# A decoder layer in fp16 pairs: another order of the query products, and the first scores of a head pair moved beside the value products

### What is the reference?

```python
# x: (2, 512, 1024); 32 heads of 128, blocks of 64 positions
qkv = silu(x @ qkv_w.T)                  # q, k, v of every head
# decayed linear attention, scanned over the blocks of each head:
scores = einsum('bhnd,bhmd->bhnm', cq, ck) * diag_decay
out = scores @ cv + (cq * q_decay) @ kv
kv = kv * block_decay + (ck * k_decay).T @ cv
attn = norm_w * rms_normalised(attn)     # over all heads
x = layernorm(x + (sigmoid(x @ gate_w.T) * attn) @ out_w.T)
x = layernorm(x + fake_quant(x) @ fake_quant(ctx))
x = layernorm(x + grouped_ffn(x[perm])[unperm])
```

### What does the change do?

Query products of the middle pairs (n = 1 to 14) are issued in the order 1, 2, 6, 7, 5, 4, 3 instead of 1, 7, 2, 6, 5, 4, 3. Output products 0 and 1 then stand after product 2, outputs 2 and 3 after product 7, and `u3` after product 7. The first scores of pair n are issued after product 4 of its value products, ahead of product 3, instead of at the start of the gate products of the next pair; for the first pair they stay where they were. The gate products of the first pair go 1, 2, 7, 6, 5, 4, 3, the split of x block 5 comes earlier, and one part of the first values comes earlier.

```diff
--- before.py
+++ after.py
@@ -632,15 +632,15 @@
             plan.part_v(v, part)
     plan.split_pair(0)
     x_sum("x_t3")
+    plan.x_split(5)
     plan.split_pair(2)
     for v in vs:
         plan.part_v(v, 2)
-    plan.x_split(5)
     x_sum("x_t2")
     plan.add("x_t4", split=plan.x_block[1])
     plan.tick("x_t4")
 
-    def product_pair(kind, n, slots):
+    def product_pair(kind, n, slots, order=(1, 7, 2, 6, 5, 4, 3)):
 
         def out(r):
             if kind == "v":
@@ -653,28 +653,22 @@
                 f()
 
         fill("start")
-        plan.product(1)
-        plan.seed()
-        fill("p1")
-        plan.product(7)
-        plan.copy_p7()
-        fill("p7")
-        plan.product(2)
-        out(0)
-        fill("p2")
-        plan.product(6)
-        plan.add_u3()
-        fill("p6")
-        plan.product(5)
-        plan.add_c22()
-        out(3)
-        fill("p5")
-        plan.product(4)
-        out(2)
-        fill("p4")
-        plan.product(3)
-        out(1)
-        fill("p3")
+        met = set()
+        for i in order:
+            fill(f"to{i}")
+            plan.product(i)
+            met.add(i)
+            if i == 1:
+                plan.seed()
+            elif i == 7:
+                plan.copy_p7()
+            elif i == 5:
+                plan.add_c22()
+            if i in (6, 7) and {6, 7} <= met:
+                plan.add_u3()
+            if i in (2, 5, 4, 3):
+                out({2: 0, 5: 3, 4: 2, 3: 1}[i])
+            fill(f"p{i}")
 
     for n in range(NG):
         first, last, stashing = n == 0, n == NG - 1, 0 < n <= B * KT // 2
@@ -702,13 +696,13 @@
 
         product_pair("gate", n, {
             "p1": [lambda: plan.x_split(4)],
-            "p7": [part(1), load_next, lambda: plan.x_split(6)],
-            "p6": [lambda: plan.part_v(vs[0], 3), gate(0), part(0), end_v(0, 0)],
+            "p2": [part(1), load_next, lambda: plan.x_split(6)],
+            "to6": [lambda: plan.part_v(vs[0], 3)],
+            "p6": [lambda: plan.part_v(vs[1], 3), gate(0), part(0), end_v(0, 0)],
             "p5": [gate(3), end_v(1, 0), part(1)],
             "p4": [gate(2), part(2)],
             "p3": [gate(1), lambda: plan.add("quant_consts")],
         } if first else {
-            "start": [] if n == 1 else [score(0)],
             "p1": ([score(0)] if n == 1 else []) + [part(0)],
             "p7": [attend(0), score(1)],
             "p2": [part(1)],
@@ -716,11 +710,11 @@
             "p5": [part(2)],
             "p4": [attend(2), score(3)],
             "p3": [gate(1), split_vo],
-        })
+        }, (1, 2, 7, 6, 5, 4, 3) if first else (1, 7, 2, 6, 5, 4, 3))
         gate_rest = [gate(3), gate(2)]
         product_pair("q", n, {
             "p7": [part(0)],
-            "p6": [lambda: plan.part_v(vs[1], 3), part(1)],
+            "p6": [part(1)],
             "p5": [end_v(0, 1)],
             "p4": [part(2)],
         } if first else {
@@ -731,11 +725,12 @@
             "p3": [value(1)],
         } if last else {
             "p1": [attend(3)] + gate_rest,
-            "p7": [part(0)] + out(0, 1),
-            "p6": out(2, 3) + [part(1)],
+            "p2": [part(0)] + out(0, 1),
+            "p6": [part(1)],
+            "p7": out(2, 3),
             "p5": out(4, 5),
             "p4": [part(2)],
-        })
+        }, (1, 2, 6, 7, 5, 4, 3) if not (first or last) else (1, 7, 2, 6, 5, 4, 3))
         if not first:
             plan.load_decay(n * GH)
             plan.load_decay(n * GH + 1)
@@ -758,6 +753,7 @@
                 "p2": [part(0)],
                 "p6": out(14, 15) + [part(1)],
                 "p5": [part(2)],
+                "p4": [lambda: plan.scores(n, UNITS[0])],
             })
```

### What did one profiled run look like?

The page is one execution under the profiler, slowest core; times in us unless marked ns, Lnnn a source line. Parts: engine busy times, 40 slices in busy tenths (PEclk is TensorE's granted clock), DMA queues, the critical chain, the costliest instruction groups (busy, mean ns, idle before and its releaser), DMA issues.

```text
span 2041.6 us, 25320 instructions
## 1 busy us (share of the span) xinstructions
PE 1890.1 (93%) x9330; PEld 895.2 (44%) x9337; DVE 1276.3 (63%) x1785; ACT 868.8 (43%) x1269; POOL 499.2 (24%) x410
## 2 busy tenths in 40 slices
PE   6989999999999999999999999999999999986895
PEld 4444444444444444444444444444444445543421
DVE  7566756666666666666665656565656656568633
ACT  5443534444344534344443434343444435414652
POOL 3222122221222221222212212112221112013354
PEclk9989999999999999999999999999999999998898
DMA  4112222231322222222311212121222112411311
GB/s 177 42 62 83 63 83 62 77 89 42 99 67 87 79 83 63 83 63 73 93 42 63 73 53 82 52 62 53 63 72 62 42 60 76 153 45 61 105 56 67
DMA packets 105306, 148.54 MB, mean 73 GB/s; under 512 B 62560, under 2 KB 70880, under 8 KB 104160
## 3 DMA queue, kind: packets, MB, share of 16 engines
q1 hardware_dynamic: 93728, 134.23, 20.8%
q0 software_dynamic: 2560, 8.39, 1.3%
q10 hardware_dynamic: 8896, 4.28, 0.7%
HBM read 119.63 MB, written 12.58 MB: 65 GB/s over the span
## 4 chain that ended last, share of the span: by engine, by line
PE 66%; DVE 15%; ACT 8%; issue 5%; POOL 3%; DMA 3%; SPq 0%; ACTq 0%; DVEq 0%; POOLq 0%
PE bank L1040 17%; PE bank L1063 13%; PE bank L1065 13%; PE bank L1064 13%; DVE bank L1428 2%; ACT w_pair L1212 2%; DVE w_pair L1329 2%; DVE w_vo L1329 2%; DMA raw_pair<-w_vt 2%; DVE scores_split L1329 2%; PE bank L1105 1%; PE bank L1107 1%; PE bank L1106 1%; DVE bank L1384 1%; PE bank L1182 1%
## 5 line engine op out<-in xcount | busy, mean ns | idle before, releaser
L1063 PE MATMUL bank<-x_blocks,w_pair 128*128 128x512 f16 x1736 | 667.6, 385 | 59.8 <-ACT gate_units L1238 45.5
L1064 PE MATMUL bank<-x_blocks,w_pair 128*128 128x512 f16 x1736 | 666.4, 384 | 0.0
L1065 PE MATMUL bank<-x_blocks,w_pair 128*128 128x512 f16 x1736 | 665.8, 384 | 0.0
L1040 PE MATMUL bank<-w_vo,gated_split 128*128 128x512 f16 x1440 | 330.6, 379 | 3.7 <-DVE scores_split L1329 3.7
L1537 POOL TENSOR_TENSOR sums_pair<-raw_pair 128x512 f32<-128x512 f32 x62 | 87.1, 1405 | 913.6 <-DVE w_pair L1329 667.9
L1063 PEld LDWEIGHTS bank<-x_blocks,w_pair 128*128 128x128 f16 x1736 | 171.5, 99 | 269.8 <-ACT gate_units L1238 47.9
L1065 PEld LDWEIGHTS bank<-x_blocks,w_pair 128*128 128x128 f16 x1736 | 171.7, 99 | 210.9 <-issue 10.9
L1064 PEld LDWEIGHTS bank<-x_blocks,w_pair 128*128 128x128 f16 x1736 | 171.6, 99 | 198.3 <-issue 8.3
L1329 DVE SCALAR_TENSOR_TENSOR w_pair<-raw_pair,w_pair 128x1024 f16<-128x1024 f32 x124 | 160.6, 1295 | 117.9 <-ACT w_pair L1212 117.9
L1040 PEld LDWEIGHTS bank<-w_vo,gated_split 128*128 128x128 f16 x1440 | 141.0, 98 | 174.3 <-DVE scores_split L1329 5.0
L1546 POOL TENSOR_TENSOR ssq<-ssq,sig 128x512 f32<-128x512 f32 x64 | 81.6, 1276 | 493.0 <-ACT sig L1263 493.0
(11 more groups left out here) (172 smaller groups left out, 2191.1 us busy)
## 6 DMA issues: line engine op xcount, KB each, us to landing
raw_pair<-w_qk SPq DMA_DIRECT2D x32, 1024.0 KB, 5.0
raw_pair<-w_gate SPq DMA_DIRECT2D x16, 1024.0 KB, 4.9
raw_pair<-w_out SPq DMA_DIRECT2D x16, 1024.0 KB, 4.9
raw_pair<-w_vt SPq DMA_DIRECT2D x14, 1024.0 KB, 4.8
decay_sb<-decay SPq DMA_DIRECT2D x32, 256.0 KB, 5.2
raw_pair<-ctx_in SPq DMA_DIRECT2D x8, 1024.0 KB, 4.9
acc<-x_t SPq DMA_DIRECT2D x4, 1024.0 KB, 11.5
ctx<-raw_pair SPq DMA_DIRECT2D x8, 512.0 KB, 2.8
```

The source lines that it names most:

```text
L1040: last = pe.matmul(out, a, b, start=m == 1, stop=m == n)
L1063: pe.matmul(bank[:, :], w_hi, x_hi, start=fresh and k == 0, stop=False, skip_group_check=not fresh)
L1064: pe.matmul(bank[:, :], w_hi, x_lo, start=False, stop=False, skip_group_check=not fresh)
L1065: mm = pe.matmul(bank[:, :], w_lo, x_hi, start=False, stop=k == QT - 1, skip_group_check=not fresh)
```

### How long did it take before?

| | before |
|---|---|
| median of 3 runs | 2046.71 us (2044.19 to 2052.72) |
| the profiled execution | 2043.44 us, span 2041.6 us |
| TensorE (PE) busy | 1890.1 us, 93% |
| VectorE (DVE) busy | 1276.3 us, 63% |
| ScalarE (ACT) busy | 868.8 us, 43% |
| GpSimd (POOL) busy | 499.2 us, 24% |
| granted TensorE clock, mean | 0.975 |

### What was expected?

The prediction took TensorE, busy 93% of the span, to set the time. Gains of 65 (wait and clock before product 7), 12 (scores) and 2 (start), less 2 for new waits, made 77: 2046.7 to 1970 us, 8 in 10 between 1957 and 1990.

### What happened to the run time?

Faster: a run takes 3.4% less time than it did.

The changed kernel takes 1979.28 us (median of 4 runs, 1974.67 to 1981.31) against 2047.05 us for the kernel before: a ratio of 0.9662, 95% interval 0.9636 to 0.9689, so 67.8 us less (64.8 less than 13 later runs of that kernel, median 2044.04 us). The profiled execution took 1979.36 us with a span of 1976.7; the mean granted clock rose from 0.975 to 0.986.

A forecast was written before the change was run, and what follows sets the result against it.

The forecast's parts named there:

- 3.24 us wait ahead of product 7: Query products: TensorE's wait for the bank the gate output holds, fourteen times, 45.5 us, was to go entirely.
- The lowered clock: Matmuls of product 7, after its wait: 1.4 us lost to a lower clock, 20 us in fourteen, all to be regained.
- The first attention product of a pair: Its 1.2 us wait behind the scores' chain on VectorE, thirteen times, 15.6 us: earlier scores were to save 12 us.
- Short new waits: Product 7 now stands right ahead of product 5, with its copy and the addition between: 2 us allowed for new waits.
- three stops per pair: In the long middle TensorE stops almost only in three places, once per pair of heads; the change acts on two.
- The 2 us at the start: Start of the kernel: the first pair's new order may save 2 us.
- The strongest counter-argument: Product 7's copy and the addition queue, product 5 waits over 3 us per pair, the clock falls again: about 2050 us.
- The scores' term: First attention product of a pair: scores starting one product (2.6 us) earlier were to save 12 us of 15.6.

### Why was the prediction right in its main step, and wrong in the smaller ones?

**The main cause.** The gain comes from the new order of the query products, which keeps TensorE supplied while ScalarE frees the bank that product 7 needs and a gate output still holds. With that order alone the kernel took 1979.6 us against 2044.0 for the kernel before, the same as with the full change (1979.3). The prediction said that the 3.24 us wait ahead of product 7, fourteen times, 45.5 us, would vanish. It did: the changed kernel has no such wait, since products 2 and 6 and two output products give TensorE 7.8 us of other work before product 7 asks for the bank (1006.77 to 1014.55 us in one pair, where the bank was free at 1009.98). Product 5, which now follows product 7 closely, does not stop either. Counted from start to start (each matmul's start to the next one's, beyond the step that it has at full clock), the waits were worth 47.8 us. One part stays open: the other order in the first pair of heads was in every run but those of the kernel before, so its share was not measured alone.

**The lowered clock, 20 us forecast, 17.7 measured.** The prediction took one wait, saw the twelve matmuls behind it take 4.00 us in place of 2.6 (granted clock 0.64 in that stretch, a mix of 1.2 and 2.4 GHz), and multiplied 1.4 us by fourteen. In the kernel before only eleven of the fourteen middle pairs show a granted clock below 1.00; three have 1.00 and are about 1.4 us shorter (111.92 against 113.35) with nearly the same wait. One of the eleven lost 2.9 us, as its clock stayed low for twice as long, so the eleven come to 17.7 us, 1.6 each. In the changed kernel all fourteen have 1.00. The mechanism was right, the count was not, and a price that was too low made up for part of it by luck. The Trainium skill, in "TensorE: Matmul & The Clock Gate", section "Part 1: The HAM clock gate", says that back-to-back matmuls of 512 columns start 426.7 ns apart in the throttled state and 215.7 ns apart once it is lifted; the trace agrees with 0.43 and 0.22 us.

**The first attention product of a pair, 12 us forecast, 3.6 measured.** The change starts the first scores of a pair earlier. This was the wrong step: the prediction took a wait of 1.2 us for a gain of nearly 1.2 us once its releaser came earlier, and did not ask what stood right behind. Two things did. The transposed values that the product also reads land at nearly the same time: in one pair their transpose is issued at 1189.82, after the low half on VectorE, and the product starts at 1194.64 after waiting 0.77 us for it. And the earlier scores push the last value result back on ScalarE and VectorE, so the work behind it there comes late, and the second attention product waits up to 0.8 us, for the last part of the second scores (written at 337.03, product at 337.14 in one pair). The two waits do not add freely. From start to start, the first product loses 0.2 to 1.05 us and the second 0.13 to 0.95, but together they lose 1.17 to 1.19 us in every one of the fourteen pairs, where the first alone loses 1.36 or more with the scores in their old place: a later first product only shortens the wait of the second. So the gain is 0.2 us in most pairs, and a little more in the few where the transposed values had held the first product up. With one weight split taken out of ScalarE's queue there, the second product no longer waited, but product 2 of the query products then waited 0.5 us fourteen times for its seed (ScalarE's copy of product 1, which must be made before product 2 adds to the same bank), and the time stayed at 1980.3 us. With the scores' move taken back alone the median moved by 0.3 us, and the fourteen pairs by 3.6.

**Short new waits, 2 us allowed, 2.1 measured, but in another place.** The prediction looked for them at product 5, behind product 7's copy and the addition. None came there. They stand ahead of product 2, which in the new order follows product 1 with only the last attention product between, and loses 0.15 us in each pair to the seed. The size was right by luck.

The prediction also counted three stops per pair. The third, for an addition on VectorE, came only nine times (6.4 us) and is the same in both kernels.

**The start and the end.** The 2 us at the start came to 0.8 (first attention product at 111.74 in place of 112.54), though in the six other runs with the same start it came at 108.9 to 111.6, so one trace of each kernel does not settle that term. And the stretch from the last attention product to the end took 2 us more in the profiled execution of the changed kernel (215.5 against 213.6); in the other runs, which do the same work there, it lay between 213.5 and 218 us, so that is no effect of the change.

**The strongest counter-argument** was that product 7's copy would queue behind a weight split and stop product 5. It did not: ScalarE had been idle for 3.62 us when product 7 ended, since its weight splits were done by 1013.72 us, while product 6 ran, and product 7's copy began at 1017.34. In all, 67.8 us were gained where 77 were forecast, most of them from the wait for the gate output, which was read straight from the list of waits (45.5 us there, 47.8 from start to start). The scores' term makes up most of what was missed.

### What carries over to other kernels?

A wait that one engine causes late is best filled with work that needs neither that engine's result nor anything just made: with output products put straight in front of product 7 the long wait went too, but 1.0 us of a new one came, since their weights were not split yet (1991.6 us). Price a long wait as its length plus the slow matmuls behind it, and count those over all repeats and not from one. A wait whose other inputs arrive within a microsecond is worth only the distance to the next of them, and the same holds for the next product in line: here a wait of 1.36 us gave way to 1.18 us spread over two.

### What did the runs show of the hardware that was not expected?

Taking work off one short wait made the kernel slower. With the earlier scores alone, in the old query order, the attention products lost 16.5 us in place of 19.2 (start to start) and the time rose from 2044.0 to 2048.8 us, because the clock was now lowered after all fourteen of the 3.24 us waits in place of eleven: 25.4 us in place of 17.7. In each of its ten runs the mean granted clock was 0.971 to 0.973, against 0.975 to 0.979 in 13 runs of the kernel before. Over the runs the rows show this: after waits of 3.24 us the clock fell in 11 of 14 and 14 of 14 pairs; with a wait of 2.1 us in each pair, in 4 of 14; with stops of 1.0 and 0.8 us, in none. The same wait can fall either way; what decides it in a single pair was not tried.

VectorE's weight split took 2.22 us where it usually takes 1.2, when it began just after an addition on GpSimd. VectorE and GpSimd in the changed kernel:

```profile
1012.81 2.22 DVE L1325 SCALAR_TENSOR_TENSOR w_pair<-raw_pair,w_pair 128x1024 f16<-128x1024 f32 x1 [0.25 <-ACT w_pair L1208]
...
1012.68 1.27 POOL L1538 TENSOR_TENSOR sums_pair<-raw_pair,sums_pair 128x512 f32<-128x512 f32 x1
```

GpSimd's addition ends at 1013.95, and 1.08 us later VectorE's split is done, so it seems to have stood nearly still until then. The changed kernel has 22 such splits of 2.2 us in its pairs and the kernel before 8, every one begun 0.10 to 0.13 us after a GpSimd addition. The fourteen that GpSimd joined 1.0 us after they had begun took 1.23 us, as long as those alone. These splits became 121 ns longer in the mean (1295 to 1416, 124 times), 15 us more of VectorE's time, and TensorE's list of waits shows none for them. The Trainium skill, in "SBUF — State Buffer", section "Who interferes with whom", says that a VectorE instruction with two SBUF inputs contends with a GpSimd instruction that reads SBUF, and that the order of issue decides which of the two blocks. Both inputs of the split lie in SBUF, and the trace agrees on VectorE's side: 2.2 us as the later one, 1.23 us as the earlier.
